# Counting the exponentials' buffers on over chunks, and one square root fewer in every fourth head

## The diff under test

Slots of Y are now numbered by (16 m + head) modulo 6, with m the chunk modulo 3, so that a head always reuses the slot of the head six before it, across chunks as well. Each of the four engines' loops over 7 chunks becomes one chunk in line and a loop of two turns with three chunks each. The two joined square roots of heads 2 and 3 of a group become single ones. In head 3 of each group VectorE writes u (u + 1) to Y after the burst, once the slot is free; ScalarE takes one root of it, GpSimd adds u, and ScalarE takes Ln(2 x + 1) and Exp(-x).

```diff
-            SQUARED = ()
+            SQUARE_FROM = 3
...
+                TURN = 3
+                def y_number(m, h):
+                    return (m * H + h) % YR
...
                         def main(c, m, first):          # ScalarE
                             for h0 in range(0, H, 4):
-                                for h in (h0, h0 + 1, h0 + 2):
-                                    joined = h == h0 + 2
-                                    y = y_two(h) if joined else flat(y_slot(h))
-                                    u = u_two(h) if joined else flat(Um[:, h % UR])
-                                    if h >= YR:
-                                        eng.wait_ge(s["pvh_done"], c * PAIRS + (h - YR) // 2 + 2)
-                                    elif not first and h < 4:
-                                        eng.wait_ge(s["pvh_done"], c * PAIRS + h // 2)
-                                    eng.wait_ge(s["u_ready"], c * HALVES + 2 * h + (4 if joined else 2))
+                                for h in range(h0, h0 + 4):
+                                    y, u = flat(y_slot(m, h)), flat(Um[:, h % UR])
+                                    if h == h0 + SQUARE_FROM:
+                                        eng.wait_ge(s["y_ready"], c * (H // 4) + h0 // 4 + 1)
+                                        eng.activation(y, y, ACT.Sqrt).then_inc(s["s_ready"], 1)
+                                        continue
+                                    if not first or h >= YR:
+                                        eng.wait_ge(s["pvh_done"], c * PAIRS + h // 2 - 1)
+                                    eng.wait_ge(s["u_ready"], c * HALVES + 2 * h + 2)
                                     eng.activation(y, u, ACT.Sqrt, bias=1.0)
-                                    eng.activation(u, u, ACT.Sqrt).then_inc(s["s_ready"], 2 if joined else 1)
+                                    eng.activation(u, u, ACT.Sqrt).then_inc(s["s_ready"], 1)
...
-                                for h in (h0, h0 + 2):
-                                    y = y_two(h)
-                                    eng.wait_ge(s["t_ready"], c * H + h + 2 + UR)
-                                    eng.activation(y, y, ACT.Ln)
-                                    eng.drain()
-                                    eng.activation(y, y, ACT.Exp, scale=-2.0).then_inc(s["y_exp"], 2)
+                                y = y_two(m, h0)
...
+                                y2, y3 = flat(y_slot(m, h0 + 2)), flat(y_slot(m, h0 + 3))
+                                eng.wait_ge(s["t_ready"], c * H + h0 + 3 + UR)
+                                eng.activation(y2, y2, ACT.Ln)
+                                eng.wait_ge(s["t_ready"], c * H + h0 + 4 + UR)
+                                eng.activation(y3, y3, ACT.Ln, scale=2.0, bias=1.0)
+                                eng.drain()
+                                eng.activation(y2, y2, ACT.Exp, scale=-2.0).then_inc(s["y_exp"], 1)
+                                eng.activation(y3, y3, ACT.Exp, scale=-1.0).then_inc(s["y_exp"], 1)
...
                             def burst(g, after):        # VectorE
...
+                                square(g)
+                            def square(g):
+                                h0 = 4 * g + SQUARE_FROM
+                                eng.drain()
+                                if not first or h0 >= YR:
+                                    eng.wait_ge(s["pvh_done"], c * PAIRS + h0 // 2 - 1)
+                                for h in range(h0, 4 * g + 4):
+                                    u = flat(Um[:, h % UR])
+                                    eng.scalar_tensor_tensor(out=flat(y_slot(m, h)), in0=u, scalar=1.0, in1=u, op0=ALU.add,
+                                                             op1=ALU.mult).then_inc(s["y_ready"], 1)
...
-                        main(0, True)                   # each of the four engines
-                        with eng.Fori(1, B) as c:
-                            main(c, False)
+                        main(0, 0, True)
+                        main(1, 1, False)
+                        with eng.Fori(0, (B - 2) // TURN) as k:
+                            for i in range(TURN):
+                                main(TURN * k + (i + 2), (i + 2) % TURN, False)
```

More of the change, by code:

```diff
@@ L1162, in attn1, with y_slot, y_two @@
                 y_more = dn1[:, :, :, :].rearrange("p u b d -> p (u b d)").rearrange("p (n t q) -> p n t q", n=2, t=TPC)
-                def y_slot(h):
-                    n = h % YR
+                TURN = 3
+                def y_number(m, h):
+                    return (m * H + h) % YR
+                def y_slot(m, h):
+                    n = y_number(m, h)
                     return Y[:, n] if n < YR - 2 else y_more[:, n - (YR - 2)]
-                def y_two(h):
-                    n = h % YR
+                def y_two(m, h):
+                    n = y_number(m, h)
                     two = Y[:, n:n + 2] if n < YR - 2 else y_more[:, 0:2]
@@ L1176, in u_two @@
                     return Um[:, h % UR:h % UR + 2].rearrange("p n t q -> p (n t q)")
[L1178 to L1183, removed]
                 def flat(a):
@@ L1400, in _, with add, main @@
                         eng.sem_inc(s["rstd_ready"], 1)
-                        def add(c, h):
+                        def add(c, m, h):
                             eng.wait_ge(s["s_ready"], c * H + h + 1)
-                            eng.tensor_tensor(flat(y_slot(h)), flat(y_slot(h)), flat(Um[:, h % UR]),
+                            eng.tensor_tensor(flat(y_slot(m, h)), flat(y_slot(m, h)), flat(Um[:, h % UR]),
                                               ALU.add).then_inc(s["t_ready"], 1)
-                        def main(c, first):
+                        def main(c, m, first):
                             load_rows_gpsimd(eng, c)
@@ L1410, in main @@
                             for h in range(0, 4):
-                                add(c, h)
+                                add(c, m, h)
                             sides_gpsimd(eng, c + 1)
                             for h in range(4, 8):
-                                add(c, h)
+                                add(c, m, h)
                             assemble_gpsimd(eng, c + 1)
@@ L1456, in _ @@
-                        main(0, True)
-                        with eng.Fori(1, B) as c:
-                            main(c, False)
+                                y = y_two(m, h0)
+                                eng.wait_ge(s["t_ready"], c * H + h0 + 2 + UR)
+                                eng.activation(y, y, ACT.Ln)
+                                eng.drain()
+                                eng.activation(y, y, ACT.Exp, scale=-2.0).then_inc(s["y_exp"], 2)
+                                y2, y3 = flat(y_slot(m, h0 + 2)), flat(y_slot(m, h0 + 3))
@@ L1487, in scale @@
                                                          op1=ALU.mult).then_inc(s["u_ready"], 1)
[L1488 to L1496, removed]
                             def burst(g, after):
@@ L1581, in _, with outputs @@
                         eng.sem_inc(s["pvh_done"], 1)
-                        def outputs(c, pair, kts):
+                        def outputs(c, m, pair, kts):
                             if kts[0] == 0:
@@ L1594, in outputs @@
                                     v0 = (kt * H + h) * VC
-                                    last = eng.matmul(ps[j:j + 32, OUT, :], VA[:, v0:v0 + 32], y_slot(h)[:, kt, :],
+                                    last = eng.matmul(ps[j:j + 32, OUT, :], VA[:, v0:v0 + 32], y_slot(m, h)[:, kt, :],
                                                       start=(kt == 0), stop=(kt == TPC - 1))
@@ L1598, in outputs, with main @@
                                 last.then_inc(s["pvh_done"], 1)
-                        def main(c, first):
+                        def main(c, m, first):
+                            before_m = (m + TURN - 1) % TURN
                             def difference(n):
@@ L1648, in turn_four, with pair_in_burst @@
                                 turn_tensor(eng, k, i0 + 3, WINDOW_BANKS[3])
-                            def pair_in_burst(n, pair, i):
+                            def pair_in_burst(n, m, pair, i):
                                 if i in (5, 6):
-                                    outputs(n, pair, (i - 5,))
+                                    outputs(n, m, pair, (i - 5,))
                                 if i == 7:
-                                    outputs(n, pair, (2, 3))
+                                    outputs(n, m, pair, (2, 3))
                             ahead(0)
@@ L1663, in main @@
                             if not first:
-                                outputs(c - 1, 5, (0, 1, 2, 3))
+                                outputs(c - 1, before_m, 5, (0, 1, 2, 3))
                             eng.wait_ge(s["turned"], c * TURNS + EARLY + 4)
@@ L1670, in after0 @@
```

(24 more changed lines are left out.)

## What the kernel has to compute

```python
q_norm_sq = jnp.sum(q * q, axis=-1, keepdims=True)
k_norm_sq = jnp.sum(k * k, axis=-1)[:, :, None, :]
qk = jnp.einsum('bhnd,bhmd->bhnm', q, k)
diff_sq = jnp.maximum(q_norm_sq + k_norm_sq - 2.0 * qk, 0.0)
denom = jnp.maximum((1.0 - q_norm_sq) * (1.0 - k_norm_sq), 1e-06)
cosh_arg = jnp.maximum(1.0 + 2.0 * diff_sq / denom, 1.0)
distance = arccosh(cosh_arg)
attn = jax.nn.softmax(-distance, axis=-1)
out = jnp.einsum('bhnm,bhmd->bhnd', attn, v)
```

## Baseline

| what | value |
|---|---|
| time, median of 3 runs | 3408.45 us (3400.47 to 3408.81) |
| time of the profiled execution | 3408.97 us |
| its span | 3407.0 us |
| busy in the span: TensorE, VectorE, ScalarE, GpSimd | 2957.1, 2230.0, 1884.4, 875.3 us |
| busy in the 137 us from 2386 us (about one chunk of the second attention) | TensorE 120.13, VectorE 102.43, ScalarE 125.95, GpSimd 88.16 us |
| granted TensorE clock in that stretch | 0.64 of full speed |

### One profiled run, no edit

One profiled execution on the slowest core, in us unless ns is written; L12 is line 12 of the kernel. 1 busy time (PEld: TensorE's weight loads), 2 busy tenths in 40 slices (PEclk: granted clock), 3 DMA queues, 4 the chain that ended last, 5 costly groups with the idle time before them and its releaser, 6 DMA issues. The chain is left out here.

```text
span 3407.0 us, 52574 instructions
## 1 busy us (share of the span) xinstructions
PE 2957.1 (87%) x17862; PEld 2174.2 (64%) x17862; DVE 2230.0 (65%) x5046; ACT 1884.4 (55%) x2052; POOL 875.3 (26%) x584
## 2 busy tenths in 40 slices
PE   4999968888769999799995888898888888589999
PEld 4888846666658888699994233343333333279998
DVE  5555557777645555666666677777777777366665
ACT  2222246767622222333433988989889899533333
POOL 1000010000000000100003566757656667310000
PEclk9999979998979999899996666666666666699999
DMA  2000000000000000100000000000000000100000
GB/s 81 0 0 0 0 1 1 0 0 0 0 1 0 0 0 2 48 0 0 0 0 0 1 0 0 0 0 0 0 0 0 0 0 0 50 1 0 0 0 25
DMA packets 3188, 17.98 MB, mean 5 GB/s; under 512 B 1088, under 2 KB 2112, under 8 KB 2112
## 3 DMA queue, kind: packets, MB, share of 16 engines
q1 hardware_dynamic: 3136, 17.32, 1.3%
HBM read 15.22 MB, written 2.10 MB: 5 GB/s over the span
## 5 line engine op out<-in xcount | busy, mean ns | idle before, releaser
L1404 POOL TENSOR_TENSOR A_Y<-A_Y,A_U 128x2048 f32<-128x2048 f32 x96 | 435.2, 4557 | 319.9 <-ACT A_U L1447 319.9
L1623 PE MATMUL ps<-A_QT,A_KT 9*128 9x512 f32 x512 | 288.3, 658 | 145.6 <-DVE A_U L1486 110.0
L140 POOL TENSOR_TENSOR rstd<-var_eps,half_neg 128x4 f32<-128x4 f32 x45 | 49.7, 1105 | 1209.1 <-DVE var_eps L120 1183.9
L1486 DVE SCALAR_TENSOR_TENSOR A_U<-ps,A_U 128x1024 f32<-128x1024 f32 x256 | 311.5, 1217 | 65.9 <-PE ps L1623 65.9
L1478 DVE TENSOR_SCALAR A_U<-ps 128x1024 f32<-128x1024 f32 x256 | 308.8, 1216 | 58.5 <-PE ps L1611 56.8
L1623 PEld LDWEIGHTS ps<-A_QT,A_KT 9*128 9x128 f32 x512 | 117.6, 284 | 297.2 <-DVE A_U L1486 236.1
L257 ACT ACTIVATE F1b_act<-ps 128x512 f32<-128x512 f32 x256 | 153.2, 598 | 246.9 <-PE ps L223 230.6
L257 ACT ACTIVATE F1a_act<-ps 128x512 f32<-128x512 f32 x256 | 153.2, 598 | 243.3 <-PE ps L223 226.9
L1595 PE MATMUL ps<-A_Y,A_VA 128*32 128x512 f32 x768 | 269.7, 839 | 15.5 <-ACT A_Y L1454 15.5
L1611 PE MATMUL ps<-A_QT,A_KT 28*128 28x512 f32 x512 | 259.1, 615 | 5.2 <-DVE A_U L1478 3.7
L257 ACT ACTIVATE F0b_act<-ps 128x512 f32<-128x512 f32 x160 | 95.6, 598 | 273.5 <-PE ps L223 273.5
(11 more groups left out here) (338 smaller groups left out, 6693.7 us busy)
## 6 DMA issues: line engine op xcount, KB each, us to landing
dn<-in_down SPq DMA_DIRECT2D x2, 2048.0 KB, 12.2
stage<-in_up SPq DMA_DIRECT2D x1, 2560.0 KB, 9.3
X<-in_x SPq DMA_DIRECT2D x1, 2048.0 KB, 7.8
F1a_up<-in_up SPq DMA_DIRECT2D x1, 2048.0 KB, 8.0
F1b_up<-in_up SPq DMA_DIRECT2D x1, 2048.0 KB, 7.4
out_x<-X SPq DMA_DIRECT2D x1, 2048.0 KB, 6.3
dn<-in_down SPq DMA_DIRECT2D x1, 1280.0 KB, 12.2
qkv_w_s<-in_w_qkv SPq DMA_DIRECT2D x2, 192.0 KB
```

Source lines behind the costliest of these rows:

```text
L1404: eng.tensor_tensor(flat(y_slot(h)), flat(y_slot(h)), flat(Um[:, h % UR]), ALU.add).then_inc(s["t_ready"], 1)
L1486: eng.scalar_tensor_tensor(out=u, in0=g_pair(), scalar=CLAMP, in1=u, op0=ALU.min, op1=ALU.mult).then_inc(s["u_ready"], 1)
L1623: last = eng.matmul(ps[:, 4 + b, :], KT[r:r + 9, h // 2, kt * P:(kt + 1) * P], QT[r:r + 9, h // 2, :], start=True, stop=True)
```

## Measured

Slower: a run takes 1.5% more time than it did.

The change made the kernel slower: 3458.43 us, median of 4 runs (3451.08 to 3459.97), against 3408.63 us for the kernel before, measured beside it. The ratio is 1.015, with a 95% interval of 1.0136 to 1.0164. The loss lies in the second attention. From VectorE's first relu there to the first activation of the next feed-forward layer the trace of before shows 1836.7 to 2995.2 us, that is 1158.5 us; the trace after shows 1829.1 to 3036.4 us, 1207.3 us, or 48.8 us more; the spans of the two traces differ by 42.3 us (3449.3 against 3407.0), as the rest was 6.5 us shorter in that execution. One chunk takes about 143.4 us where it took 136.55 us (starts of the same batch statistics' aggregation in successive chunks: 2464.76 and 2608.17 after, 2583.75 and 2720.30 before).

A forecast was written before the change was run, and what follows sets the result against it. A loop of TensorE and VectorE was taken to bound the chunk, with ScalarE's 116 us relief becoming waiting. Some 4 us gained in the last drain against 4 us of late squares gave 3408 us, range 3385 to 3440.

The forecast's parts named there:

- no change as the likeliest case: Whole kernel: time within 0.3% of before, chance 0.48; faster by over 0.3% had 0.22, slower 0.30.
- the square takes at most 2.43 us, and so costs 0.5 us a chunk: VectorE after the bursts: 32 squares, at most 2.43 us each, mostly fit idle gaps; 0.5 us a chunk, 4 us in all.
- the way to slower: VectorE's squares beside GpSimd's adds run at half rate, each overrunning by some 2.5 us: 80 us, 3488 us; slower 0.30.
- ScalarE doesn't set the pace: Second attention: ScalarE is busiest but has slack; the 116 us taken from it were expected to turn into waiting.
- ScalarE's wait at a chunk's start goes: First head of each chunk: ScalarE's 8.16 us wait for TensorE's multiplication of the pair is removed, 8 x 8.16 us.
- the square's own length and its wait for the pair: VectorE after bursts: square waits for the pair multiplied at the burst's end, then takes at most 2.43 us; 4 us in all.
- 4 us gained at the stage's end: End of the second attention: the last group's drain behind the last burst gains some 4 us from ScalarE's relief.
- make the next cast 0.3 us late: Burst 0: the square ends near 2268.8 against 2268.54 for VectorE's next cast, 0.3 us late.

## Afterwards

### Why the prediction was wrong

**Wrong: the time.** 3408 us was predicted, 3385 to 3440, with no change as the likeliest case. It is 3458.43 us, 1.5% slower, outside the range.

**The main cause.** GpSimd's adds of 128x2048 take 4.55 us each (median). A VectorE square that begins while one executes stands still until it ends. So does the small variance step ahead of the third burst. Both stand between two bursts, on the loop of TensorE and VectorE that sets the chunk's pace. With the adds cut to 128 columns and nothing else altered, the changed kernel took 3404.82 us, the time of before (ratio 0.9993). With the adds whole but each in four instructions it took 3417.91 us, against 3405.99 us for before in that session. Short adds in the kernel before the change brought no time that can be measured. By the length of the second attention in the traces, short adds save 46.9 us in the changed kernel and 2.9 us in the kernel before: the lockout is worth 44 of the 48.8 us that it grew.

**Where it bit.** From the start of a burst's last scaling to VectorE's next step on the loop, in one chunk each:

| after burst | to | kernel before, us | changed, whole adds, us | changed, short adds, us | whole minus short |
|---|---|---|---|---|---|
| 2 | first cast | 2333.97 to 2339.29, 5.32 | 2203.26 to 2211.14, 7.88 | 2328.76 to 2334.53, 5.77 | 2.11 |
| 3 | first cast | 2231.01 to 2236.60, 5.59 | 2239.40 to 2246.00, 6.60 | 2226.36 to 2232.13, 5.77 | 0.83 |
| 0 | first cast | 2263.03 to 2268.54, 5.51 | 2273.30 to 2280.86, 7.56 | 2258.55 to 2266.12, 7.57 | 0.00 |
| 1 | next relu | 2301.22 to 2312.66, 11.44 | 2313.43 to 2325.03, 11.60 | 2298.71 to 2307.43, 8.72 | 2.88 |

(Bursts are counted from 0.) Whole adds cost 5.8 us against short ones, of the 6.9 us by which these two chunks differ. The largest part isn't the square: behind burst 1 the square ran in 2.29 us, but the variance step took 3.25 us instead of 0.17. Before the change it took 1.57 us (median). The root of ScalarE that waits for the pair now lets the third add start at 2320.54 us, just before the variance step, so that it waits for nearly a whole add. Behind burst 0 the square ran 1.7 us longer than alone and that cost nothing: with short adds VectorE waited 1.70 us for TensorE's projection at that place.

Against the kernel before, the places differ otherwise: 2.6, 1.0, 2.1 and 0.2 us longer. The 2.1 us behind burst 0 aren't the lockout, as they stay with short adds. They aren't the square either: with only the slots' numbering changed and no square, that stretch took 5.55 us in one chunk, at a granted TensorE clock of 0.73 of full speed, and 7.56 us in the next, at 0.50. Behind burst 1 the kernel before waited 5.67 us for TensorE (granted clock 0.61); the changed kernel waits for nothing there (0.88), and with short adds it is 2.7 us shorter than before (0.82). So without the lockout the change loses behind burst 0 what it wins behind burst 1; with it the longer variance step uses up the gain. That it is the clock which moves these 2 us from one place to the other is a reading of the rows; no run tests it.

**Wrong step: the square takes at most 2.43 us, and so costs 0.5 us a chunk.** The chunk grew by 6.8 us. The 2.43 us were twice the scaling's 1217 ns. The scaling reads PSUM and SBUF and never took over 1.226 us; the square reads SBUF twice. Alone it takes 2.29 us, as reckoned, but on average it took 3.35 us. A duration was carried over from an operation with other operands. GpSimd's adds weren't laid beside it, though in the kernel before they run at three of the four places where squares would stand. The variance step had no term at all: it took 3.25 us in a chunk, 1.7 us more than before.

**Named, but weighed too low, and with the wrong mechanism: the way to slower.** The prediction said that squares next to GpSimd's adds might run at half the rate, 80 us in all, and gave slower 0.30. The engine pair was right, and 44 us came of it. It isn't a rate but a stop until the add ends: squares that began 2.23, 0.31 and 1.81 us before an add's end were all over 2.14 to 2.16 us after it. The kernel before had a row of this already: a variance step of 128x4 elements that takes 1.60 us. It ended 0.03 us after the end of an add. It wasn't read.

**Right: ScalarE doesn't set the pace.** It is busy 119.97 us in a chunk of 143.3 us, against 125.5 us in 136.6 us before, and 5.5 us of relief brought nothing: with short adds in both, the changed kernel took 3404.82 us and the kernel before 3407.52 us, no difference that can be measured. With the slots' numbering alone and the old roots the kernel took 3407.64 us.

**Half right: ScalarE's wait at a chunk's start goes.** It went from the first head, and came back at the third, whose slot is freed by the pair that is multiplied at the burst's end. Its waits for TensorE in the roots rose from 62.2 to 157.7 us.

**About right in size: the square's own length and its wait for the pair.** The prediction counted 4 us for 8 chunks and 4 us gained at the stage's end, so nothing in all. Without long adds the change costs 4.8 us in the stage (1160.4 us against 1155.6 us), and the total can't be told from before. The reason given for it fits less well: behind burst 0 the square was to make the next cast 0.3 us late, but there the cast waited for TensorE.

### What to carry to other kernels

Before work is moved to VectorE, look at what GpSimd executes at that place. An operation that reads SBUF twice cost about its own length plus what was left of GpSimd's instruction here, and small steps on the same path can be hit harder than the moved one. If both must stay, cut GpSimd's instructions: four short adds for one took 33.6 us off the second attention here (3417.91 us for 3458.43 us in all), with the same sums. A small operation whose duration in a trace is many times that of its like (here 1.60 or 3.25 us for 0.17) is a sign of such a lock.

### What the runs showed of the hardware

- A VectorE step from SBUF to SBUF over 128x4 elements, with one tensor input, is held as well: 0.17 us with short adds, 3.25 us with long ones. The Trainium skill's page "SBUF — State Buffer", section "SBUF: two separate sides", calls the port pair of VectorE and GpSimd an exclusive lock; beside operations with two SBUF inputs it names VectorE's 2-port performance modes as the other case that takes it. The step's end with the add agrees with a lock; no row here shows in which mode the step ran.
- Not every VectorE step is held. The batch statistics (0.87 us for four at 2320.46, and 0.38 us for four aggregations at 2321.41) ran at their usual speed beside the add that began at 2320.54 and held the variance step behind them. Relu and scaling, from PSUM, have a maximum of 1.226 us in the kernel after.
- It works the other way as well. In the changed kernel with short adds, an add that began at 2332.39 us, during a square from 2332.32 to 2334.61, took 2.54 us instead of 0.46. With whole adds, a pair that began at 2210.69 us, before a square was over at 2211.22, took 9.49 us; pairs that meet no square take 9.02 to 9.10 us.
- TensorE's granted clock changes level within a chunk, and where it does so moves. At the transition behind burst 0 it was 0.76 before the change (2262 to 2270 us), and 0.50 after it (2272 to 2280 us), the lower level of 1.2 GHz, though TensorE was busy 7.96 of those 8 us. With short adds it was 0.50 there too (2258 to 2266 us), in a kernel whose time equals that of before, so it doesn't explain the 49.8 us by which the change made the kernel slower.
